# Outer attention: the weighing of a tile before the next maximum, its product on GpSimd, the layer norm's scaling on ScalarE

**Profiler page.** One profiled execution on the slowest core, in us unless ns is written; L12 is line 12 of the kernel. 1 busy time (PEld: TensorE's weight loads), 2 busy tenths in 40 slices (PEclk: granted clock), 3 DMA queues, 4 the chain that ended last, 5 costly groups with the idle time before them and its releaser, 6 DMA issues.

```text
span 2772.6 us, 38672 instructions; the slowest of 8 cores (2735.7 to 2772.6 us)
## 1 busy us (share of the span) xinstructions
PE 2109.6 (76%) x13208; PEld 1053.4 (38%) x13208; DVE 1175.4 (42%) x2171; ACT 799.3 (29%) x1432; POOL 563.6 (20%) x471
## 2 busy tenths in 40 slices
PE   1678883547777762999999982877777379999999
PEld 0233331224444441444444441444444134444554
DVE  4648882235666651322213111456666232312311
ACT  0332110234555541212111110455555221111111
POOL 3423225212222210001011103122222002111220
PEclk9989996568999985999999996689999589999999
DMA  9894557992111104122121218611111311211311
GB/s 205 188 171 124 160 160 153 155 151 63 58 58 58 58 31 142 31 61 74 48 84 46 76 43 213 117 58 55 50 54 51 131 64 69 61 61 62 107 69 39
DMA packets 85545, 253.68 MB, mean 91 GB/s; under 512 B 10774, under 2 KB 21399, under 8 KB 82540
## 3 DMA queue, kind: packets, MB, share of 16 engines
q1 hardware_dynamic: 69676, 189.68, 20.7%
q0 software_dynamic: 15680, 61.52, 14.6%
HBM read 232.46 MB, written 84.58 MB: 114 GB/s over the span
## 4 chain that ended last, share of the span: by engine, by line
PE 60%; DVE 9%; issue 8%; ACT 7%; DMA 6%; DVEq 5%; POOL 2%; SPq 2%; another core or an unknown queue 1%; ACTq 0%; POOLq 0%
PE ag L840 25%; PE fb L698 8%; PE ag L860 7%; PE yb L860 6%; PE sc L658 3%; DVE nmx L1202 3%; PE ss L743 2%; DMA xin<-xall 2%; ACT hT L905 1%; PE av L781 1%; DMA msh<-mid 1%; ACT pp L933 1%; DMA xa<-xall 1%; PE ss L755 1%; DVEq L1144 1%
## 5 line engine op out<-in xcount | busy, mean ns | idle before, releaser
L840 PE MATMUL ag<-xT,wpl 128*128 128x512 bf16 (+1 forms) x3440 | 692.5, 364 | 5.2 <-ACT xT L968 5.2
L840 PEld LDWEIGHTS ag<-xT,wpl 128*128 128x128 bf16 x3440 | 336.6, 98 | 358.8 <-issue 12.0
L1202 DVE TENSOR_REDUCE nmx<-ss 128x1 f32<-128x640 f32 x296 | 230.1, 819 | 325.2 <-PE ss L758 325.2
L1265 DVE SCALAR_TENSOR_TENSOR hh<-ag,b1c,gl 128x512 bf16<-128x512 f32 (+1 forms) x220 | 156.3, 710 | 488.8 <-ACT gl L986 479.9
L698 PE MATMUL fb<-wqkvs,hT 128*128 128x512 bf16 x968 | 258.3, 415 | 95.8 <-ACT hT L905 64.7
L933 ACT ACTIVATE pp<-ss,nmx 128x640 bf16<-128x640 f32 x296 | 235.4, 797 | 315.7 <-DVE nmx L1202 251.2
L986 ACT ACTIVATE gl<-ag,b1c 128x512 bf16<-128x512 f32 (+1 forms) x210 | 137.7, 656 | 591.6 <-PE ag L840 591.6
L860 PE MATMUL ag<-wpl,hh 128*128 128x512 bf16 x880 | 199.4, 380 | 0.0
L1303 POOL TENSOR_TENSOR rsr<-ver,mhalf 128x1 f32<-128x1 f32 x60 | 36.0, 600 | 747.5 <-DVE ver L1014 747.5
L860 PE MATMUL yb<-wpl,hh 128*128 128x512 bf16 x748 | 169.5, 379 | 15.4 <-DVE hh L1265 15.4
L698 PEld LDWEIGHTS fb<-wqkvs,hT 128*128 128x128 bf16 x968 | 92.1, 103 | 223.8 <-issue 150.9
(11 more groups left out here) (143 smaller groups left out, 2573.6 us busy)
## 6 DMA issues: line engine op xcount, KB each, us to landing
wpl<-w POOLq DMA_DIRECT2D x16, 1376.0 KB, 63.5
mid<-xres SPq DMA_DIRECT2D x37, 512.0 KB, 2.6
rt<-mid SPq DMA_DIRECT2D x37, 512.0 KB, 3.8
msh<-mid SPq DMA_DIRECT2D x72, 256.0 KB, 4.8
xin<-xall SPq DMA_DIRECT2D x32, 512.0 KB, 6.3
xa<-xall SPq DMA_DIRECT2D x23, 512.0 KB, 5.5
wpl<-w2b SPq DMA_DIRECT2D x42, 256.0 KB
w2b<-w POOLq DMA_DIRECT2D x20, 512.0 KB, 82.4
```

The costliest lines, as they stand in the source:

```text
L840: mm = t.matmul(ag[2 * (j % 2) + x][:, 0:N], w1[l][k][:, c0:c0 + 128], xT[g % 2][k][:, 0:N], start=(k == 0), stop=(k == KC - 1))
L1202: v.tensor_reduce(out=nmx[:, hd:hd + 1], in_=ss[h][:, 0:640], axis=AX, op=OP.max, negate=True).then_inc(*up("mx", (l, i, p, h)))
L1265: v.scalar_tensor_tensor(out=hh[j][0:kk, 0:N], in0=ag[2 * (j % 2)][0:kk, 0:N], scalar=b1c[l][0:kk, 2 * j:2 * j + 1], in1=gl[j % 2][0:kk, 0:N],
```

**Starting point.**

| | us |
|---|---|
| median of 3 runs | 2767.08 (2762.6 to 2882.36) |
| the profiled execution, its own time | 2774.19 |
| span of its slowest core | 2772.6 |
| busy in the span: PE, DVE, ACT, POOL | 2109.6, 1175.4, 799.3, 563.6 |
| last chain in the span: PE, DVE, issue | 60%, 9%, 8% |

**Task.**

```python
# outer layer, DIM = 1024, 16 heads of 64, T = 4096, B = 4
x = x + attn(layernorm(x))
x = x + ffn(layernorm(x))        # ffn: two layers of local attention and a gated MLP

def attn(x):                     # keys and values are 64 chunk summaries
    summary = mean of x over the 64 tokens up to each multiple of 64
    q = x @ Wq + bq; k = summary @ Wk + bk; v = summary @ Wv + bv
    scores = where(end of chunk <= position, q @ k.T / 8, -inf)
    return softmax(scores) @ v @ Wo + bo
```

**Patch.** In each turn DVE weighs tile s-1 before it takes the maxima of tile s. It makes only the sums and their reciprocals; GpSimd multiplies the exponentials by them at the head of its turn. The scaling of the layer norm moves from DVE to ACT, behind the copy of the transposes, with a bias of minus mean times reciprocal deviation that GpSimd computes (nbr).

```diff
--- before.py
+++ after.py
@@ -331,6 +331,7 @@
         pr = [sbt(f"pr{i}", DIM, BF16, p0_) for i in range(2)]
         pT = [sbt(f"pT{i}", DIM, BF16, p0_) for i in range(2)]
         x2t = [sbt(f"x2t{i}", DIM, F32, p0_) for i in range(2)]
+        nbr = sbt("nbr", 2, F32, p0_)
         p0_.close()
 
         pb_ = contextlib.ExitStack()
@@ -880,7 +881,22 @@
             for p in range(KC):
                 a.wait_ge(*at("vwp", p))
                 a.copy(out=VW[:, p, :], in_=mp[p % 2]).then_inc(*up("vwe", p))
-            for s in range(NW + 2):
+            def norm_a(u):
+                a.wait_ge(*at("nb", u))
+                if u >= 2:
+                    if u - 2 >= 4:
+                        a.wait_ge(*at(f"xfs{u % 2}", u - 2))
+                    a.wait_ge(*at(f"xfbs{u % 2}", u - 2))
+                key = "xff" if u != 4 else "xf4"
+                a.activation(out=xft[u % 2], in_=x2t[u % 2], func=AF.Identity,
+                             scale=rsr[:, u % 2:u % 2 + 1], bias=nbr[:, u % 2:u % 2 + 1]
+                             ).then_inc(*up(key, u))
+                if u == 4:
+                    a.wait_ge(*at("xf4", 4))
+                    a.activation(out=xft[0][:, 512:DIM], in_=xft[0][:, 512:DIM],
+                                 func=AF.Copy, scale=z4[:, 0:1]).then_inc(*up("xff", u))
+
+            for s in range(NW + 3):
                 if s < NW:
                     for h in range(2):
                         a.wait_ge(*at("sub", (s, h)))
@@ -895,6 +911,8 @@
                     if u >= 2:
                         a.wait_ge(*at("oM", (u - 2, 1)))
                     a.copy(out=pT[u % 2], in_=pt[u % 2]).then_inc(*up("pte", u))
+                if 0 <= s - 3 < NW:
+                    norm_a(s - 3)
 
             for l in range(2):
                 def evict(f):
@@ -1071,16 +1089,13 @@
                                     in_=pr[u % 2][:, 512 * h:512 * h + 512]
                                     .rearrange("p (h c) -> p h c", **h3), axis=AX, op=OP.add)
                 v.drain()
-                v.reciprocal(out=stA[:, 48:64], in_=stA[:, 32:48])
-                v.drain()
-                for h in range(2):
-                    p3 = pr[u % 2][:, 512 * h:512 * h + 512].rearrange("p (h c) -> p h c", **h3)
-                    v.tensor_tensor(out=p3, in0=p3, in1=stA[:, 48 + 8 * h:56 + 8 * h]
-                                    .unsqueeze(2).broadcast_to([128, 8, NSLOT]),
-                                    op=OP.mult).then_inc(*up("pn", (u, h)))
+                if u >= 1:
+                    v.wait_ge(*at("pn", (u - 1, 1)))
+                v.reciprocal(out=stA[:, 48:64], in_=stA[:, 32:48]).then_inc(*up("rza", u))
 
             def add_x(u):
                 if u >= 2:
+                    v.wait_ge(*at("xff", u - 2))
                     if u - 2 >= 5:
                         v.wait_ge(*at(f"x2s{u % 2}", u - 2))
                 v.wait_ge(*at("xpb", u))
@@ -1094,29 +1109,11 @@
                 stats(x2t[u % 2], u % 2, mvr[:, 2 * (u % 2):2 * (u % 2) + 2],
                       ver[:, u % 2:u % 2 + 1], ("a", u))
 
-            def norm_a(u):
-                v.wait_ge(*at("rs", ("a", u)))
-                if u >= 2:
-                    if u - 2 >= 4:
-                        v.wait_ge(*at(f"xfs{u % 2}", u - 2))
-                    v.wait_ge(*at(f"xfbs{u % 2}", u - 2))
-                i = v.tensor_scalar(out=xft[u % 2], in0=x2t[u % 2],
-                                    scalar1=mvr[:, 2 * (u % 2):2 * (u % 2) + 1],
-                                    scalar2=rsr[:, u % 2:u % 2 + 1], op0=OP.subtract,
-                                    op1=OP.mult)
-                if u == 4:
-                    v.drain()
-                    i = v.tensor_scalar_mul(xft[u % 2][:, 512:DIM], xft[u % 2][:, 512:DIM],
-                                            z4[:, 0:1])
-                i.then_inc(*up("xff", u))
-
-            for s in range(NW + 4):
+            for s in range(NW + 2):
+                if 0 <= s - 1 < NW:
+                    weigh(s - 1)
                 if s < NW:
                     outer(s)
-                if 0 <= s - 1 < NW:
-                    weigh(s - 1)
-                if 0 <= s - 3 < NW:
-                    norm_a(s - 3)
                 if 0 <= s - 2 < NW:
                     add_x(s - 2)
 
@@ -1318,9 +1315,23 @@
             cast_in(wqkv[0], wqkv_d[0], "wql0", 0)
             cast_in(wo[0], wo_d[0], "wql0", 0)
             for s in range(NW + 3):
+                if 0 <= s - 1 < NW:
+                    u = s - 1
+                    g.wait_ge(*at("rza", u))
+                    for h in range(2):
+                        p3 = pr[u % 2][:, 512 * h:512 * h + 512] \
+                            .rearrange("p (h c) -> p h c", **h3)
+                        g.tensor_tensor(out=p3, in0=p3, in1=stA[:, 48 + 8 * h:56 + 8 * h]
+                                        .unsqueeze(2).broadcast_to([128, 8, NSLOT]),
+                                        op=OP.mult).then_inc(*up("pn", (u, h)))
                 u = s - 2
                 if 0 <= u < NW:
                     root(ver[:, u % 2:u % 2 + 1], rsr[:, u % 2:u % 2 + 1], ("a", u))
+                    g.wait_ge(*at("rs", ("a", u)))
+                    g.tensor_scalar(out=nbr[:, u % 2:u % 2 + 1],
+                                    in0=mvr[:, 2 * (u % 2):2 * (u % 2) + 1],
+                                    scalar1=rsr[:, u % 2:u % 2 + 1], scalar2=-1.0,
+                                    op0=OP.mult, op1=OP.mult).then_inc(*up("nb", u))
                 if 0 <= u - 1 < NW:
                     g.wait_ge(*at("xff", u - 1))
                     g.dma_start(out=rows(hb_d[0], u - 1), in_=xft[(u - 1) % 2]
```

**Estimate beforehand.** The prediction took a ring of load, add, products, transposes, copy and scaling to bound the outer attention: 69 us lost over loads 7 to 22, about 8 us off, stated as about +59 us, 2826 us, between 2792 and 2856.

**After the run.** New time over old: 1.0301, so slower.

The changed kernel takes 1.0301 times as long, 95% interval 1.0272 to 1.0331: about 83 us more on 2764. The forecast was +59 us, 2826 us, with a range up to 2856, so the way and the mechanism were right and the size was short. In some executions of either kernel the cores of one die run slower than the others, so the ratio compares undisturbed executions alone (of the changed kernel 2846.27, 2847.65 and 2850.6 us), and as one die was disturbed in its profiled execution, all its rows come from core 5 of the other die. The span of that core is 2836.5 us; the median of its die is 2839.7 us against 2761.5 before.

A forecast was written before the change was run, and what follows sets the result against it.

The forecast's parts named there:

- Removing DVE's products and scaling removes PE's wait for it: Outer attention: PE works 8.8 us of 10.4 us a tile; some 1.6 us waiting for DVE's weighed tile goes.
- The ring binds, from the load of tile 7 on: Outer attention: SyncE's wait exists from tile 4, so loads 7 to 22 each cost 4.3 us, 69 us in all.
- The turn is 14.7 us: Outer attention, one tile's transposes to the next's: copy, scaling, transfers 6.8, add 2.35, products 2.3, transposes 0.6, handing over 0.5.
- The kernel before takes 10.4 us a tile there: Outer attention before the change: tiles 3 to 22 follow each other every 197.7/19 = 10.4 us.
- The tiles before the ring gain, and its entry uses up slack, together 8 us less: Outer attention, tiles before the ring: about 1 us gained each, with slack used at entry, together about 8 us.
- PE's clock may fall, but the scores are not in the ring: Outer attention: PE's idle time may lower its clock, but the scores lie outside the ring; no size given.
- The sum: Whole kernel: about +59 us, giving 2826 us, with the rest of the kernel unchanged.
- The rival named, a turn below 9.2 us by quick transfers: Outer attention: quick stores and load leave PE the limit, gaining some 1.2 us a tile, about 2744 us; no separate chance.
- the cast store's part: Outer attention: GpSimd's cast store, issued at the same moment as the load, may cost the load something; no size given.

**Why the prediction was right in its mechanism and short in its size.**

The forecast was +59 us; measured are 1.0301 times the time before, about 83 us. The main cause of the loss is a ring through the orders of four queues that the change closed, 66 of the 76 us that core 5 loses in the outer attention, shown by opening it and by shortening it. With the two changed orders and the two moved operations, the transposes of tile s wait for GpSimd's products. GpSimd makes them only behind its add to xa(s), which waits for a load. SyncE issues that load only after the scaled tile s-3, and ACT makes that tile only after the copy of the transposes of s-1, and so on from tile to tile. One tile thus needs a whole turn of 15.5 us, where the kernel before needed 11.5. With only GpSimd's add put a turn later the changed kernel took 2729.71 us, 0.9834 of the kernel before; with only ACT's scaling put ahead of its copy, 0.9987; with only the load put ahead of the stores, 1.0097 instead of 1.0301.

Point by point:

- "Removing DVE's products and scaling removes PE's wait for it": right where the ring is open. The wait was larger than forecast, 11.5 - 8.8 = 2.7 us a tile and not 1.6. With GpSimd's add a turn later the turn fell to 9.0 us, close to the 8.8 us that PE works for a tile, and to 8.9 with the products back on DVE. In the changed kernel itself only tiles 1 to 6 show it, 6.9 us together, as forecast.
- "The ring binds, from the load of tile 7 on": right. Tile 7 is the first that loses, and the chain holds just the links that were named.
- "The turn is 14.7 us": it was 15.5 (the terms themselves add up to 14.8). The transfers took 7.5 us from the first store's issue to the add instead of 6.8. The transposes took 1.0 us instead of 0.6 in 11 of the 16 tiles from tile 7 on; at 357.1 us, after 4.6 us in which PE was idle, the granted clock was 0.50, the lower of its two levels (1.2 GHz), and at 342.1 us, after 2.3 us, it was 1.00 (2.4 GHz). The two products took 2.0 instead of 2.3.
- "The kernel before takes 10.4 us a tile there": wrong. Its output product at 229.83 us belongs to tile 4 and not to tile 3, since the chain holds no output product of tiles 0 and 1, and the mean mixed the quicker first tiles with the later ones. Tiles 7 to 20 took 11.54 us each. The two errors nearly cancel: the forecast of the ring's cost was 69 us, and measured are 7.5 for the turn into it and 58.7 for the 15 after it, 66 together.
- "The tiles before the ring gain, and its entry uses up slack, together 8 us less": this is the step that failed. The tiles did gain and tile 7 did lose, but the first tile had no term in the sum. The same order on GpSimd, its add to xa(0) ahead of the first products, made the first tile wait for the first load, which lands 35 us after its issue while the weights come in. PE's first transposes waited until 188.52 us; they had run at 174.28. Tile 0 was 13.8 us late, so tiles 0 to 6 cost 6.9 us where the forecast had 8 less, a miss of about 15 us. With the add a turn later the transposes ran at 172.60; the wait for the first load was still there, but fell on tile 1 and cost less: the output product of tile 6 came 90.3 us after the issue of the first load, against 108.0 in the changed kernel and 97.3 before.
- "PE's clock may fall, but the scores are not in the ring", and so nothing in the sum: mostly right, but it was not nothing. The granted clock of the stage fell from 0.91 to 0.79. The transposes are in the ring, and their 0.4 us in 11 tiles come to nearly 5 of the 66 us; the last output product, which nothing covers, took 6.57 us instead of 3.61 at a granted clock of 0.54.
- Together 66 + 7 + 3 = 76 us, which is what the beginning of the next stage shows on core 5. On the four cores of its die it is 76 to 85 us, 79 in the mean, and the median span of that die grew by 78 us. The ratio's 83 us are those of the slowest core of an execution. Core 5's own span grew by 64 us only; where it regained 12 us behind this stage was not looked into.
- The sum: 69 us for the ring less 8 are 61 and not 59.
- The rival named, a turn below 9.2 us by quick transfers, did not come about: with the load issued ahead of the stores it was still 12.0 us.

The Trainium skill, DMA: Bandwidth & Descriptors, section Issuing engines are not separate DMA queues, says that transfers started by SyncE and by GpSimd run on the same 16 DMA engines and interleave. The trace agrees: with GpSimd's cast store issued 0.4 us ahead of the load (345.52 and 345.96) the loads landed after 6.5 us in the median. In the kernel before, where it was issued 2.5 us behind the load, and in the run with ACT's scaling ahead of its copy, 3.1 us behind, they landed after 5.5. So an estimate of the cast store's part, which the forecast named without a price, is 1 us a turn; it was not moved by itself.

**What to carry to other kernels.**

Before moving work between engines that run their lists in order, follow one buffer through all of them and ask whether a wait of one list now stands ahead of what another list needs in the same turn; add up the links of each ring that closes within one turn, transfers and waits for stores too. A cheap instruction that waits for a load (here an add of 2.3 us) belongs behind, not ahead of, the operation that the critical engine waits for. Count such a ring at both ends of the loop: it also holds the first tile for the first load, which here took 35 us where a later one took 6.5.

**What the runs showed of the hardware.**

DVE's two products of 128x512 bfloat16 took 1.29 us together with GpSimd idle, and 2.34 us where GpSimd's add of 2.33 us was still running over their first 1.2 us, in the kernel before:

```profile
365.69 2.33 POOL L1330 TENSOR_TENSOR xa<-xa,bob 128x1024 f32<-128x1024 f32 x1 [2.51 <-DMA xa<-xall]
...
366.83 2.34 DVE L1078 TENSOR_TENSOR pr<-pr,stA 128x512 bf16<-128x512 bf16 x2
...
381.11 1.29 DVE L1078 TENSOR_TENSOR pr<-pr,stA 128x512 bf16<-128x512 bf16 x2
```

GpSimd's add was not longer for it: 2.33 us, where the median of all is 2.34. The Trainium skill, SBUF — State Buffer, section Who interferes with whom, states that a DVE instruction with two operands in SBUF contends with a GpSimd instruction that reads SBUF; the trace agrees. Unexpected was the gain that this hides: with the products back on DVE but ahead of the maxima their mean was 750 ns instead of 911, and the kernel was the fastest of all, 2722.72 us. The products of the kernel before, then a pair in their new place:

```profile
L1078 DVE TENSOR_TENSOR pr<-pr,stA 128x512 bf16<-128x512 bf16 x43 | 37.5, 911 | 1.6
```

```profile
284.66 2.35 POOL L1336 TENSOR_TENSOR xa<-xa,bob 128x1024 f32<-128x1024 f32 x1 [4.32 <-DMA xa<-xall]
...
287.65 1.29 DVE L1096 TENSOR_TENSOR pr<-pr,stA 128x512 bf16<-128x512 bf16 x2
287.71 1.29 POOL L1326 TENSOR_SCALAR nbr<-mvr,rsr 128x1 f32<-128x1 f32 x1 [0.17 <-POOL rsr L1304]
```

From 262 to 370 us 7 of the 10 pairs of the kernel before overlapped an add of GpSimd and took 2.1 to 2.6 us; in the new place all 12 pairs lay beside the adds and took 1.29 to 1.31 us. There the wait went the other way: GpSimd's nbr, a median of 0.26 us, took up to 1.29 us where a pair on DVE ran at the same time. What the new place is worth to the kernel's time was not tried by itself.
